# Attention heads kept undivided in device memory and divided after the last head

### What does this kernel compute?

```python
# x: (2, 1024, 256); 16 heads of 16; ctx: (2, 64, 192)
x = x + attn(layernorm(x))          # self-attention, below: the change lies here
x = x + cross_attn(layernorm(x))    # 16 heads of 64 over 64 context rows
x = x + ffn(layernorm(x))           # routed to 8 experts of 64

def attn(x):
    q, k, v = split(x @ Wqkv.T)                        # 16 heads of 16
    logits = q @ k.T * 0.25 + pos_bias[head, |i - j|]  # (batch, head, 1024, 1024)
    return (softmax(logits) @ v) @ Wout.T
```

### Which lines change?

The raw heads and their sums are copied from PSUM by VectorE alone into one of four buffers (`o_sb`) and stored in device memory after each unit. v has sixteen columns of ones instead of one, so the sum stands in sixteen rows. No transposes are left in the loop or after it. The sums come back spread over 128 partitions, in pieces (heads 0 to 7, 8 to 11, 12 and 13, 14, and the two units of head 15), VectorE inverts them at fixed places in its stream, the inverses go out and come back repeated for sixteen rows, and GpSimd and VectorE multiply the heads, already in the layout that the projection reads, by them. The projection is cut in two halves by chunk of heads. The parts of queries and keys lie in device memory as (row, part, token) instead of (part, row, token).

```diff
-        d_q = nc.dram_tensor("d_q", (3, H * DH, TOK), BF16, kind="Internal").ap()
-        d_k = nc.dram_tensor("d_k", (3, H * DH, TOK), BF16, kind="Internal").ap()
+        d_q = nc.dram_tensor("d_q", (H * DH, 3, TOK), BF16, kind="Internal").ap()
+        d_k = nc.dram_tensor("d_k", (H * DH, 3, TOK), BF16, kind="Internal").ap()
         d_bound = nc.dram_tensor("d_bound", (H, TOK), BF16, kind="Internal").ap()
         d_line = nc.dram_tensor("d_line", (H, LINE), F32, kind="Internal").ap()
         d_max = nc.dram_tensor("d_max", (2, S), BF16, kind="Internal").ap()
+        d_ho = nc.dram_tensor("d_ho", ((H + 1) * 2 * DH, TOK), F32, kind="Internal").ap()
+        d_inv = nc.dram_tensor("d_inv", (H, TOK), F32, kind="Internal").ap()
+        d_rec = nc.dram_tensor("d_rec", (B, 2 * DH, S), F32, kind="Internal").ap()
...
-                sp.dma_start((d_q, d_k)[half][:, e * P:(e + 1) * P, n * 512:(n + 1) * 512].rearrange("r q t -> q r t"),
+                sp.dma_start((d_q, d_k)[half][e * P:(e + 1) * P, :, n * 512:(n + 1) * 512],
...
-                        v = bass.AP(tensor=src.tensor, offset=head * (DH * TOK) + (b * S + part * H * DH * TOK),
-                                    ap=[[step * H * DH * TOK, n], [TOK, DH], [1, S]])
+                        rows_ = [[TOK, n * DH]] if step and n == 3 else [[3 * TOK, DH]] + ([[step * TOK, n]] if n > 1 else [])
+                        v = bass.AP(tensor=src.tensor, offset=head * (3 * DH * TOK) + (b * S + part * TOK), ap=rows_ + [[1, S]])
...
+            def store_heads(padded_head, b, o, done):
+                v = bass.AP(tensor=d_ho.tensor, offset=padded_head * (2 * DH * TOK) + b * S,
+                            ap=[[D, 4], [TOK, 2 * DH], [1, D]])
+                sp.dma_start(v, o_sb[:, o, :]).then_inc(done, 16)
+            def store_unit(it, u):
+                sp.wait_ge(heads_out, it * UNITS + u + 2)
+                store_heads(it * 2 + (u + 1) // 2, (u + 1) % 2, u, heads_stored[u])
+            def all_stored(unit):
+                for o in range(UNITS):
+                    sp.wait_ge(heads_stored[o], 16 * (2 + (unit + 1 - o) // UNITS))
+            def load_raw(k, dst, chunk, rows, cols, done):
+                head = 1 + chunk * (H // CC) + rows.start // DH
+                n = (rows.stop - rows.start) // DH
+                v = bass.AP(tensor=d_ho.tensor, offset=(head * 2 + k) * DH * TOK + cols.start,
+                            ap=([[2 * DH * TOK, n]] if n > 1 else []) + [[TOK, DH], [1, cols.stop - cols.start]])
+                sp.dma_start(dst[rows, chunk, cols], v).then_inc(done, 16)
+            def load_heads(first, last, done):
+                for head in range(first, last):
+                    row = head % (H // CC) * DH
+                    load_raw(0, lnT[:, :, :], head // (H // CC), slice(row, row + DH), slice(0, TOK), done)
+            def load_sums(dst, head, n, width, done):
+                v = bass.AP(tensor=d_ho.tensor, offset=(2 * head + 3) * DH * TOK,
+                            ap=[[2 * DH * TOK, n], [width, TOK // width], [1, width]])
+                sp.dma_start(dst, v).then_inc(done, 16)
+            def spread_inverses(src, head, n, done, stored):
+                sp.wait_ge(inverted, stored)
+                v = bass.AP(tensor=d_inv.tensor, offset=head * TOK, ap=[[src.shape[1], src.shape[0]], [1, src.shape[1]]])
+                sp.dma_start(v, src).then_inc(inv_stored, 16)
+                sp.wait_ge(inv_stored, 16 * stored)
+                if n == H // CC:
+                    v = bass.AP(tensor=d_inv.tensor, offset=head * TOK, ap=[[TOK, n], [0, DH], [1, TOK]])
+                    sp.dma_start(sums_T[:, head // (H // CC), :], v).then_inc(done, 16)
+                    return
+                for k in range(head, head + n):
+                    row = k % (H // CC) * DH
+                    v = bass.AP(tensor=d_inv.tensor, offset=k * TOK, ap=[[0, DH], [1, TOK]])
+                    sp.dma_start(sums_T[row:row + DH, k // (H // CC), :], v).then_inc(done, 16)
+            def last_unit(b, done, stored):
+                sp.wait_ge(inverted, stored)
+                v = bass.AP(tensor=d_rec.tensor, offset=b * (2 * DH * S), ap=[[D, 4], [S, 2 * DH], [1, D]])
+                sp.dma_start(v, inv_unit[:, b, :]).then_inc(inv_stored, 16)
+                load_raw(0, lnT[:, :, :], 1, slice(P - DH, P), slice(b * S, (b + 1) * S), done)
+                sp.wait_ge(inv_stored, 16 * stored)
+                sp.dma_start(sums_T[P - DH:P, 1, b * S:(b + 1) * S], d_rec[b, DH:2 * DH, :]).then_inc(done, 16)
...
-            with sp.Fori(0, STEPS - 1) as it:
+            def attention(it):
                 for u in range(UNITS):
                     if u % 2 == 1:
@@ -484,6 +551,40 @@
                         load_slab(eslab[:, u // 2, :], d_eline, it * 2 + 2 + u // 2, 0, ESLAB, eslab_in[u // 2])
                     sp.wait_ge(qk_done, it * TILES + TPB * (u + 1))
                     load_stack(it * 2 + 2 + u // 2, u)
+                    store_unit(it, u)
+            for o in range(UNITS):
+                sp.sem_inc(heads_stored[o], 16)
+            with sp.Fori(0, STEPS - 3) as it:
+                attention(it)
+            all_stored(H - 1)
+            load_sums(sums_a, 0, H // 2, P, sums_in[0])
+            load_raw(0, lnT[:, :, :], 0, slice(0, P), slice(0, TOK), chunk_in)
+            attention(STEPS - 3)
+            spread_inverses(sums_a, 0, H // 2, chunk_in, 1)
+            attention(STEPS - 2)
+            all_stored(2 * (H - 4) - 1)
+            load_sums(sums_b, H // 2, 4, P // 2, sums_in[1])
+            load_heads(H // 2, H - 4, first_in)
+            store_unit(STEPS - 1, 0)
+            spread_inverses(sums_b, H // 2, 4, first_in, 2)
+            all_stored(2 * (H - 2) - 1)
+            load_sums(sums_d, H - 4, 2, P // 4, sums_in[2])
+            load_heads(H - 4, H - 2, first_in)
+            store_unit(STEPS - 1, 1)
+            spread_inverses(sums_d, H - 4, 2, first_in, 3)
+            store_unit(STEPS - 1, 2)
+            all_stored(2 * (H - 1) - 1)
+            load_sums(sums_c, H - 2, 1, DH, sums_in[3])
+            load_heads(H - 2, H - 1, first_in)
+            store_unit(STEPS - 1, 3)
+            spread_inverses(sums_c, H - 2, 1, first_in, 4)
+            all_stored(2 * H - 2)
+            last_unit(0, first_in, 5)
+            sp.wait_ge(heads_out, STEPS * UNITS + 2)
+            store_heads(H, 1, 0, heads_stored[0])
+            all_stored(2 * H - 1)
+            last_unit(1, second_in, 6)
...
-            step(pool.memset(v_all[:, :, :, DH:32], 0.0))
-            pool.memset(v_all[:, :, :, DH:DH + 1], 1.0).then_inc(v_zeroed, 1)
+            pool.memset(v_all[:, :, :, DH:32], 1.0).then_inc(v_zeroed, 1)
...
+            def scale(chunk, g):
+                cols = slice(g * 512, (g + 1) * 512)
+                pool.tensor_tensor(lnT[:, chunk, cols], lnT[:, chunk, cols], sums_T[:, chunk, cols], ALU.mult).then_inc(pool_scaled, 1)
...
+                    if scales and k % 2 == 1:
+                        pool.wait_ge(chunk_in, 32)
+                        scale(0, u)
...
+            pool.wait_ge(second_in, 32)
+            scale(1, 2)
+            scale(1, 3)
...
-                    if k % 4 == 0:
-                        u = g // TPB
-                        act.wait_ge(pv_done, it * TILES + TPB * (u + 1))
-                        heads((u - 1) % 2)
-            act.wait_ge(pv_done, (STEPS * UNITS + 1) * TPB)
-            heads(1)
-            turned_group("oT", 0)
-            turned_group("oT", 1)
...
-                    pe.wait_ge(finished, it * UNITS + u + 1)
+                    pe.wait_ge(heads_out, it * UNITS + u + 1)
...
-            def turn(wait, o):
-                pe.wait_ge(heads_out if o else dve_heads, wait)
-                for t in range(2):
-                    last = pe.transpose(ps[:, 6 + o, D + t * P:D + (t + 1) * P], o_sb[:, o, t * P:(t + 1) * P], ident[:, :])
-                last.then_inc(turned, 1)
...
-                    if i % TPB == TURN_AT:
-                        turn(it * (UNITS // 2) + (i // SPAN + 1), (i // TPB + 1) % 2)
...
+            def project(b_, n, c):
+                for i in range(2):
+                    last = pe.matmul(b_[:, i * D:(i + 1) * D], lnT[:, c, (2 * n + i) * P:(2 * n + i + 1) * P],
+                                     woT[:, c, :], start=(c == 0 and i == 0), stop=(c == CC - 1), skip_group_check=True)
                 return last
-            def project(b_, n):
-                for i in range(2):
-                    for c in range(CC):
-                        last = pe.matmul(b_[:, i * D:(i + 1) * D], lnT[:, c, (2 * n + i) * P:(2 * n + i + 1) * P],
-                                         woT[:, c, :], start=(c == 0), stop=(c == CC - 1), skip_group_check=True)
-                return last
-            pe.wait_ge(finished, STEPS * UNITS + 1)
-            end(turn_heads(job(pe, "oT", (0, 0)), 0, 0))
-            turn(STEPS * (UNITS // 2) + 1, 1)
```

(170 more changed lines are left out.)

42 lines of the change are left out of this document (8 added, 34 removed).

### What did one profiled run look like?

One profiled execution on the slowest core, in us unless ns is written; L12 is line 12 of the kernel. 1 busy time (PEld: TensorE's weight loads), 2 busy tenths in 40 slices (PEclk: granted clock), 3 DMA queues, 4 the chain that ended last, 5 costly groups with the idle time before them and its releaser, 6 DMA issues.

```text
span 584.4 us, 15109 instructions
## 1 busy us (share of the span) xinstructions
PE 554.0 (95%) x5555; PEld 325.4 (56%) x5556; DVE 454.3 (78%) x839; ACT 357.5 (61%) x459; POOL 271.3 (46%) x199
## 2 busy tenths in 40 slices
PE   8789998899999999999999999999999999978998
PEld 7674355344444444444444447656766678832486
DVE  3746623799999999999999995789698858378863
ACT  2644665799999999999999993222323232252200
POOL 3074662566666667666766665332533242120200
PEclk9999999899999999999999999999999999999999
DMA  9802554444444444434444400200000000000052
GB/s 236 249 16 85 190 168 166 141 150 149 146 149 146 149 147 147 146 121 128 129 135 147 145 13 3 76 1 1 0 2 1 1 0 2 2 0 1 19 155 82
DMA packets 31791, 54.67 MB, mean 94 GB/s; under 512 B 6028, under 2 KB 20700, under 8 KB 31756
## 3 DMA queue, kind: packets, MB, share of 16 engines
q1 hardware_dynamic: 29632, 53.18, 29.3%
q10 hardware_dynamic: 2124, 1.03, 0.9%
HBM read 45.45 MB, written 8.75 MB: 93 GB/s over the span
## 4 chain that ended last, share of the span: by engine, by line
PE 46%; SPq 21%; DVE 14%; issue 8%; DMA 6%; ACT 4%; POOL 1%; DVEq 0%; ACTq 0%; POOLq 0%
SPq L459 18%; PE ps L1160 8%; PE ps L1148 6%; PE ps L1012 6%; PE ps L1030 5%; PE ps L987 5%; PE ps L1216 5%; DMA side<-d_bound 3%; DVE ring L1550 2%; PE ps L873 2%; DMA xt<-in_x_dram 2%; PE ps L1077 2%; DVE ring L1365 2%; SPq L469 1%; ACT ring L800 1%
## 5 line engine op out<-in xcount | busy, mean ns | idle before, releaser
L1365 DVE TENSOR_TENSOR ring<-ps,side 128x1024 f32<-128x1024 f32 x192 | 226.5, 1218 | 29.1 <-PE ps L1012 26.0
L800 ACT ACTIVATE ring<-ring 128x1024 f32<-128x1024 f32 x192 | 192.2, 1058 | 4.5 <-DVE ring L1365 3.9
L603 POOL TENSOR_TENSOR ring<-ring,xn_f 128x1024 f32<-128x1024 f32 x64 | 153.5, 2398 | 88.7 <-ACT ring L795 88.7
L1012 PE MATMUL ps<-side 97*32 97x512 bf16 x2048 | 140.4, 382 | 8.4 <-DVE ring L1365 3.4
L1030 PE MATMUL ps<-ring,v_st 128*32 128x256 f32 x2048 | 134.0, 381 | 0.4 <-ACT ring L800 0.3
L1030 PEld LDWEIGHTS ps<-ring,v_st 128*32 128x32 f32 x2048 | 61.3, 110 | 52.7 <-ACT ring L800 1.6
L1012 PEld LDWEIGHTS ps<-side 97*32 97x32 bf16 x2048 | 47.0, 96 | 74.6 <-DVE ring L1365 15.7
L795 ACT ACTIVATE ring<-ps 128x1024 f32<-128x1024 f32 x64 | 65.0, 1016 | 3.6 <-PE ps L1012 3.6
L660 POOL TENSOR_TENSOR ring<-ring,x_s 128x1024 f32<-128x1024 f32 x16 | 30.4, 1901 | 78.6 <-DVE x_s L1433 78.6
L837 ACT ACTIVATE ring<-ring 128x1024 f32<-128x1024 f32 x16 | 16.9, 1058 | 77.0 <-DVE ring L1473 77.0
L1160 PE MATMUL ps<-xvw,ring 128*128 128x256 f32 x256 | 58.0, 380 | 0.6 <-ACT ring L708 0.6
(11 more groups left out here) (214 smaller groups left out, 633.9 us busy)
## 6 DMA issues: line engine op xcount, KB each, us to landing
side<-d_line SPq DMA_DIRECT2D x16, 832.0 KB, 11.4
xn_f<-d_eline SPq DMA_DIRECT2D x16, 576.0 KB, 12.1
d_k<-side SPq DMA_DIRECT2D x8, 384.0 KB, 2.5
d_q<-ring SPq DMA_DIRECT2D x8, 384.0 KB, 2.6
side<-d_q SPq DMA_DIRECT2D x32, 96.0 KB
side<-d_k SPq DMA_DIRECT2D x32, 96.0 KB
xt<-in_x_dram SPq DMA_DIRECT2D x4, 512.0 KB, 12.2
side<-d_q SPq DMA_DIRECT2D x32, 64.0 KB
```

Of the source, the lines that this page charges most:

```text
L603: pool.tensor_tensor(r_, r_, eslab[:, u // 2, jt * P:jt * P + S], ALU.mult).then_inc(factor_done, 1)
L800: act.activation(r_, r_, ACT.Exp).then_inc(exp_done, 1)
L1012: last = pe.matmul(ps[32 * c:32 * c + 32, 2 * slot_of[gi] + q, :], st_k[0:STACK, u, jt * P + 32 * c:jt * P + 32 * c + 32], st_q[0:STACK, u ...
L1365: dve.tensor_tensor(ring[:, g % TPB, :], ps[:, 2 * slot_of[g]:2 * slot_of[g] + 2, :].rearrange("p a b -> p (a b)"), slab[:, u // 2, at:at ...
```

### What were the times without the change?

| what | value |
|---|---|
| time, median of 3 | 585.93 us (585.63 to 587.45) |
| the profiled execution | 586.13 us, span 584.4 us |
| busy, share of the span | PE 95%, DVE 78%, ACT 61%, POOL 46% |
| slices 8 to 24 of 40 (14.6 us each), busy tenths | PE 9, DVE 9, ACT 9, POOL 6 to 7, DMA 4 |
| stores of 16 to 128 KB to device memory, issue to landing | 1.7 to 2.6 us |
| attention loop | first scores at 104.6 us, last addition of a bias ends at 350.1 us |

### What did the forecast say?

The loop was taken as bound by ScalarE, with TensorE and VectorE also over nine tenths busy, plus a new VectorE wait in the last turn: 585.9 + 11 - 1 = 596 us, 8 in 10 between 580 and 606.

### Did it help?

The kernel now needs 1.7% more time.

The change makes the kernel slower: 597.51 us (median of 4) against 586.39 us (median of 4), a ratio of 1.0173 (95% interval 1.0140 to 1.0206). The ratio stands for about 10.1 us; the medians are 11.1 us apart, and one of the four runs of the change took 593.25 us. The profiled execution took 597.37 us with a span of 595.6 us, 11.2 us more than the span before. The kernel before was measured again beside each experiment, at 587.73 us for four of them and 588.5 us for the last one told, so what an experiment gains on the change is taken from the ratios.

The account below looks back on a forecast made before the run.

Parts of the forecast that it names:

- That the load of the sums comes too late for its place in VectorE's stream: Last turn, after tile 4: load of sums of heads 8 to 11 issued behind last slabs and stack, landing near 335.5 us.
- How long VectorE waits there: Last turn: tile 4 done near 323.9 us before the change, sums there near 335.5; the wait uses up the 5.5 gained.
- The gain in the loop: Attention loop: ScalarE loses 16 copies of heads of 0.37 us, 5.9 us, of which 5.5 are counted.
- a rival way to a faster kernel: Queue: parts laid row by row let stacks issue sooner, sums there in time, 579 us; faster at all given 0.24.
- the work taken from VectorE and TensorE: Attention loop: divisions and transposes taken away lie beside ScalarE's work and add nothing.
- The end of the last addition: Loop's end: near 361 us instead of 350.1, +11, with about 25 us of VectorE's turn left after the sums land.
- After the loop: Last addition to first reduction of the cross-attention: 24 us instead of 25.3, -1, with five transfers near 2.4 us each.
- The strongest way to the other side: Queue issues stacks sooner, sums arrive in time, only the copies count: 585.9 - 5.5 - 1 = 579 us; faster at all 0.24.

Follow-up runs that it names:

- the last one told: The change, but head 15's raw sums loaded directly instead of its inverses going out to device memory and back: 593.52 us, ratio 1.0080 (1.0052 to 1.0109).

### Why was the prediction right in its outcome, and most of its sizes wrong?

The main cause of the slowdown is one wait. VectorE's stream holds, after tile 4 of the last turn of the attention loop, the inversion of the sums of heads 8 to 11, and their load stands in SyncE's queue behind the last bias slabs and the last stack of query and key parts. There VectorE waited 11.96 us, longer than the 10.0 us that the change had gained by the start of that turn. With the late loads of sums replaced by loads of earlier heads' sums, issued two turns sooner, no inversion waited; that kernel does the same work, but leaves out dividing heads 8 to 14 by their own sums. It took 590.3 us, a ratio of 1.0028 (1.0000 to 1.0057) to the kernel before, against 1.0173 (1.0140 to 1.0206) with the wait: 8.5 of the 10.1 us. The rest lies after the loop.

- **That the load of the sums comes too late for its place in VectorE's stream: right.** The wait was forecast from the order of the queue. With that load moved ahead of the last slabs, and nothing else changed, the wait at tile 4 disappeared, and one of 10.79 us appeared at the next inversion, at tile 15, whose load stands behind the round trip of the first inverses in the same busy queue (593.9 us). On each DMA engine, says the Trainium skill, "DMA: Bandwidth & Descriptors", section "Queues, rings and completion order", descriptors are consumed in ring order; the trace agrees, with 10.4 us from issue to landing behind the slabs and the stack where loads on the quiet queue after the loop took about 2. More stood ahead than these: the 16 DMA engines were 0.79 busy from 285 to 315 us, against 0.47 before, and the repeated inverses of heads 0 to 7 (1024 KB, issued at 288.24 us) were loaded in that stretch. No run leaves that load out, so its part in the 10.4 us is not shown.
- **How long VectorE waits there: wrong.** The prediction kept the landing of the sums at 335.5 us, as the kernel before issued its loads, and let VectorE reach the place some 5 us sooner than the 323.9 us of before: a wait of some 16.5 us, against 11.96 measured. The queue came forward with the engines instead, and the sums landed at 325.2 us. From the start of the turn that is 16.8 us, where the two old times (318.4 and 335.5) are 17.1 us apart; the likeness is luck, since the parts differ. The issues were to end 13.7 us into the turn and the load to land in 3 us; the load was issued 6.4 us into the turn and took 10.4 to land.
- **The gain in the loop, put at 5.5 us for ScalarE's copies of heads alone: wrong, it was 10.0.** Two terms were missing. The layout of the parts, taken as a rival way to a faster kernel, is one: alone in the kernel before it gave 583.99 us (ratio 0.9934), with the last turn starting 2.3 us earlier, 2.1 of it won in the first turn. The other is the work taken from VectorE and TensorE, said to add nothing: in the same six turns ScalarE's exponentials were kept waiting 2.0 us before, 2.0 with the layout alone and 0.4 after the change, nearly always for an addition of VectorE. So these short gaps closed with the rest of the change; that the transposes and divisions had caused them is argued from that and not shown by a run that takes them away alone. A turn went from 31.2 to 30.1 us on average, 1.1 less, where the two copies explain 0.7 and the gaps 0.3.
- **The end of the last addition, put 11 us later: wrong, it was 3.1 us later.** This is the error of the wait again. The forecast left the queue where it had been, with the last stack issued by 332.1 us; the issues ended at 313.9, because the queue no longer ran behind the engines. The sums so landed 10.3 us sooner than forecast, and the rest of the turn then took 27.9 us instead of about 25, with VectorE waiting 2.3 us for scores from TensorE, whose granted clock had fallen to a mean of 0.69 in the wait.
- **After the loop, put at 1 us less: wrong, it was 6.3 us more, and 1.8 more behind the first reduction.** The transfers were dearer than the 2.4 us each: from 353.55 to 368.36 the five took 14.8 us in all, with three stores of head 15 (its inverses twice, its last heads once) at 3.3 us each. Not foreseen at all was what GpSimd does there. Its multiplications of the last heads, its fills of constants and its addition of a bias fall on VectorE's normalizations, which took 8.7 and 7.4 us instead of 5.1 and 5.0. A tiny instruction of VectorE, the four writes of the first normalization and another tiny one took 1.16, 4.04 and 2.31 us, which elsewhere take 0.17, 1.39 and 0.16; the last of them ended at 382.71 us, when GpSimd's addition (380.35 us and 2.35 long) ended. With one trip through device memory left out the stretch shrank to 28.1 us, and 3.3 of the 3.5 us gained are in the first normalization. Of the 6.3 us, 2.4 were lost before the first normalization began and 3.9 from there on, a stretch in which VectorE waited for no transfer. What the held instructions alone cost stays open: with the last multiplications moved to VectorE the normalizations were 5.2 and 5.0 us, but the multiplications were held instead, and the stretch was 30.8 us. From the first reduction to the end 210.8 us were left against 209.0 before, with TensorE's granted clock at 0.66 from 390 to 405 us; in the run with the multiplications on VectorE it was 1.00 there, and 208.5 us were left. In the other three variants of the change it was 0.66 to 0.77 and 210.9 to 211.3 us were left; that the clock costs the difference is not shown by a run that changes it alone.

So that the sum came out near the measured time (596 against 597.5 us) is luck: two errors cancelled, 8 us too much until the end of the loop and 9 too little behind it. The outcome itself was forecast for a right reason, the late load.

The strongest way to the other side was told as a queue that issues its stacks sooner, so that the sums are there in time, at 579 us. The queue did issue sooner; the sums were late all the same, since the last slabs are issued only when the turn before is done, and the load stands behind them. Even with sums there in time (those of earlier heads), the kernel was no faster than before: the store of the first inverses, issued at 318.77 us, held the queue until 331.37, and from the last addition to the first reduction it then took 39.1 us.

### What carries over to other kernels?

A result that an engine's stream consumes at a fixed place should be issued ahead of the bulk loads of the same queue, not only ahead of its use: here 32 KB took 10 us to land behind slabs and a stack, and a queue that waits for its own store holds all that stands behind it. When a loop is limited by one full engine, read its remaining gaps as well as its instructions: here 0.3 us of them closed in each turn of 30. Work that is moved to the end of a stage needs a look at what the other engines do there.

### What did the runs show of the hardware?

GpSimd's timeline of the changed kernel, beside the held instructions of VectorE at 368.48, 369.68 and 380.40 us:

```profile
368.36 2.49 POOL L704 TENSOR_TENSOR lnT<-lnT,heads_f 128x512 f32<-128x512 f32 x2 [12.90 <-DMA heads_f<-d_rec]
...
380.35 2.35 POOL L772 TENSOR_TENSOR xt<-xt,bo_bc 128x1024 f32<-128x1024 f32 x1 [0.18 <-POOL r_s L766]
```

A VectorE instruction on four elements a partition, with two inputs in SBUF, lasted 2.31 us, until the GpSimd instruction that had begun 0.05 us earlier was over. The Trainium skill, "SBUF — State Buffer", section "Who interferes with whom", says that a VectorE instruction with two SBUF inputs contends with a GpSimd instruction that reads SBUF; the trace agrees, and shows the whole instruction held, not slowed in part. The holding is not confined to two tensor inputs in these runs: with one trip through device memory left out, a VectorE instruction with a single input of four elements a partition lasted 2.33 us, until an addition on GpSimd that had begun 0.05 us earlier was over. And the four writes of the first normalization took 0.69 to 1.79 us each, beside GpSimd's second multiplication until 370.85 us and then beside its fills of constants.

In and after the wait of 12 us, in which TensorE had almost nothing to do, its granted clock stood at a mean of 0.69. The scores of two tiles then took 1.71 us where they take 0.87 later: the two levels of 1.2 and 2.4 GHz. The chain of waits of the changed kernel (start, us, what; some records of the second group are missing):

```profile
331.38 1.71 PE ps L1115 x16
...
336.40 0.87 PE ps L1115 x11
```

Issuing a transfer of the same size and number of rows became cheaper with the order of the rows in device memory: in the kernel before with the layout alone changed, the three issues for keys behind slabs went from between 4.7 and 6.5 us to 1.95, and the queue, which had issued the last slabs 3.6 us after the engines were ready for them, kept up with them. In the changed kernel, with its stores in the same queue, one group of three still took 4.44 us, at 299.62 us.
